# State-space layer with a LoRA feed-forward: mask differences on VectorE, and convolution ahead of the mask

**Profile.** One profiled execution on the slowest core, in us unless ns is written; L12 is line 12 of the kernel. 1 busy time (PEld: TensorE's weight loads), 2 busy tenths in 40 slices (PEclk: granted clock), 3 DMA queues, 4 the chain that ended last, 5 costly groups with the idle time before them and its releaser, 6 DMA issues.

```text
span 4395.7 us, 69488 instructions; the slowest of 8 cores (4368.5 to 4395.7 us)
## 1 busy us (share of the span) xinstructions
PE 4243.2 (97%) x21344; PEld 1950.8 (44%) x21344; DVE 2113.2 (48%) x3480; ACT 1409.5 (32%) x2461; POOL 1581.1 (36%) x1521
## 2 busy tenths in 40 slices
PE   6999999999999999999999689999999999999996
PEld 3444444444444444444444234444444444444442
DVE  0255666666656666666564354433332333233344
ACT  0034554554545545555553121112221212110000
POOL 1023433443333333443433211114442444334455
PEclk9999999999999999999999899999999999999998
DMA  9757666666666666666534867757775777568885
GB/s 161 152 108 121 117 126 119 120 126 124 115 125 129 118 119 127 123 117 126 119 87 92 193 181 198 202 168 245 241 244 165 233 228 242 180 218 265 249 277 193
DMA packets 480741, 724.51 MB, mean 165 GB/s; under 512 B 204056, under 2 KB 322968, under 8 KB 448600
## 3 DMA queue, kind: packets, MB, share of 16 engines
q1 hardware_dynamic: 395368, 424.97, 35.6%
q0 software_dynamic: 20496, 177.63, 24.7%
q10 hardware_dynamic: 64512, 117.47, 7.2%
HBM read 667.85 MB, written 250.61 MB: 209 GB/s over the span
## 4 chain that ended last, share of the span: by engine, by line
PE 87%; DMA 6%; SPq 3%; DVE 2%; issue 1%; POOL 1%; ACT 1%; DVEq 0%; POOLq 0%; another core or an unknown queue 0%; ACTq 0%
PE PS L721 45%; PE PS L808 37%; SPq L521 2%; DMA AR<-AR 2%; PE PS L766 1%; DMA AR<-wu_bf 1%; DMA AR<-xt 1%; DMA out_fm<-AR 1%; PE PS L787 1%; PE PS L780 1%; PE PS L803 1%; PE PS L774 1%; DVE AR L1042 0%; DVE AR L1188 0%; PE PS L829 0%
## 5 line engine op out<-in xcount | busy, mean ns | idle before, releaser
L721 PE MATMUL PS<-AR 128*128 128x512 bf16 x10240 | 2259.0, 380 | 30.7 <-DMA AR<-xt 25.3
L808 PE MATMUL PS<-AR 128*128 128x512 bf16 x8192 | 1812.6, 381 | 45.3 <-DVE AR L1108 36.8
L721 PEld LDWEIGHTS PS<-AR 128*128 128x128 bf16 x10240 | 1002.7, 98 | 1226.7 <-issue 39.4
L808 PEld LDWEIGHTS PS<-AR 128*128 128x128 bf16 x8192 | 803.4, 98 | 1031.5 <-issue 79.4
L1321 POOL TENSOR_TENSOR AR<-AR 128x512 f32<-128x512 f32 x248 | 361.4, 1457 | 1093.7 <-ACT AR L944 1093.7
L1042 DVE SCALAR_TENSOR_TENSOR AR<-AR 128x256 f32<-128x256 bf16 x1152 | 613.1, 542 | 162.4 <-ACT AR L851 77.7
L1139 DVE TENSOR_TENSOR AR<-PS,AR 128x512 f32<-128x512 f32 x256 | 177.1, 692 | 1027.4 <-PE PS L808 1027.2
L944 ACT ACTIVATE AR<-AR 128x512 f32<-128x512 f32 x256 | 161.3, 630 | 1196.5 <-DVE AR L1139 1166.6
L1295 POOL TENSOR_TENSOR AR<-AR 128x512 f32<-128x512 f32 x128 | 161.9, 1265 | 878.6 <-DVE AR L1085 876.8
L980 DVE CAST AR<-PS 128x512 bf16<-128x512 f32 x320 | 219.9, 687 | 410.9 <-PE PS L721 410.2
L1057 DVE TENSOR_SCALAR AR<-PS 128x512 f32<-128x512 f32 x256 | 165.0, 686 | 361.0 <-PE PS L766 361.0
(11 more groups left out here) (110 smaller groups left out, 2201.1 us busy)
## 6 DMA issues: line engine op xcount, KB each, us to landing
AR<-win_t POOLq DMA_DIRECT2D x80, 1024.0 KB, 11.7
AR<-wu_bf SPq DMA_DIRECT2D x72, 1024.0 KB, 6.2
AR<-wo_bf SPq DMA_DIRECT2D x64, 1024.0 KB, 5.8
wo_bf<-wout_t POOLq DMA_DIRECT2D x32, 1024.0 KB, 17.3
wu_bf<-wup_t POOLq DMA_DIRECT2D x32, 1024.0 KB, 16.0
AR<-xt SPq DMA_DIRECT2D x128, 256.0 KB, 5.1
r_sp<-AR ACTq DMA_DIRECT2D x128, 256.0 KB, 5.4
AR<-r_sp SPq DMA_DIRECT2D x128, 256.0 KB, 6.1
```

The source lines that it names most:

```text
L721: mm = e.matmul(ps[0:128, 0:TT], wtile(i)[:, dc * 128:(dc + 1) * 128], xsl(it, dc), start=(dc == 0), stop=(dc == 31))
L808: mm = e.matmul(ps[0:128, 0:TT], w2(tile_of[G], dc), ysl(tt, dc), start=(dc == 0 and mat == 0), stop=(dc == 31))
```

**Old kernel.**

| what | value |
|---|---|
| time of the profiled execution | 4397.56 us (span 4395.7) |
| fastest time measured | 4395.3 us |
| spans of the 8 cores | 4368.5 to 4395.7 us, clock 0.986 to 0.988 |
| TensorE, VectorE, ScalarE, GpSimd busy | 97%, 48%, 32%, 36% |
| L766 mask matmuls, 400 to 2300 us | 230 records, 379 ns each |
| L721 projection matmuls | 10240, 380 ns each (they overlap) |
| L1057 VectorE: min of a mask half | 686 ns |
| L1042 VectorE: convolution pass, three per tile | 542 ns |
| L980 VectorE: eviction of a projection block | 687 ns |
| L1065 VectorE: 128x128 scores times triangle | 0.28 us |
| L1073 VectorE: mask product, two | 0.87 us |
| L900, L893, L851 ScalarE: exponential, SiLU, tap | 625, 413, 590 ns |
| L893 ScalarE: table loads | 127, 1283 ns each |
| L774, state matmul, of two successive units | 1208.07 and 1224.76 us |
| all DMA | 724.51 MB, mean share of the 16 DMA engines 0.65 in mid-stage |

**Task.**

```python
proj = x @ in_proj_w.T                     # gate | hbc (x, B, C) | dt
xBC  = silu(causal_conv4(hbc))             # 6144 channels
dt_p = softplus(dt + dt_bias); A = -exp(A_log)
# 64 heads of 64 channels, 8 groups with a B and a C of 128 each
state = state * exp(dt_p * A) + (dt_p * x) (outer) B      # over the tokens
y     = state . C + x * D
y     = y * rsqrt(mean(y^2 over a group) + eps) * norm_weight * silu(gate)
h1    = layernorm(x + y @ out_proj_w.T)
out   = layernorm(h1 + h1 @ W_up.T + lora_of_best_expert(h1))   # 4 experts, rank 8
```

**Patch.** The rows of L go to DRAM in f32, one row of 1024 values (8 heads times 128 tokens) per unit, and are read back replicated over the 128 partitions, three buffers deep. VectorE subtracts each partition's own L (a column of the table, which gets a fifth part) and takes the minimum with 0, per head, in place: eight operations of 128x128 f32 in place of two of 128x512 out of PSUM. ScalarE takes its exponential from that buffer. The matmuls, their operands and the zeroed patterns go. In the list of steps the three convolutions of a unit, at t + 3, 4, 5 before, stand at t - 1, t, t + 1, their transposes at t + 0.3 and on, and the load of the convolution's input at t + 5.5 in place of t + 0.5. Where a step of the unit has the same time as a convolution, the unit's comes first.

```diff
-            steps.append((t + 1.5, 1, ("mv", u + 2)))
+            steps.append((t + 1.5, 1, ("lb", u + 2)))
...
-            steps += [(t + 3 + 1.0 * k, 1, ("conv", (kb + 1) * 6 + u % 2 * 3 + k)) for k in range(3)]
-            steps += [(t + 4.3 + 1.0 * k, 1, ("tr", (kb + 1) * 6 + u % 2 * 3 + k)) for k in range(3) if u % 2 * 3 + k < 5]
+            steps += [(t - 1 + 1.0 * k, 1, ("conv", (kb + 1) * 6 + u % 2 * 3 + k)) for k in range(3)]
+            steps += [(t + 0.3 + 1.0 * k, 1, ("tr", (kb + 1) * 6 + u % 2 * 3 + k)) for k in range(3) if u % 2 * 3 + k < 5]
         if u % 2 == 0 and kb + 2 < NKB:
-            steps.append((t + 0.5, 1, ("hb", kb + 2)))
+            steps.append((t + 5.5, 1, ("hb", kb + 2)))
...
+            elif kind == "lb":
                 u, = n
                 if u == 0:
-                    e.wait_ge(d_mvw, 16 * 40)
...
+                    e.wait_ge(d_lst, 16 * 8)
+                if u >= 3:
+                    e.wait_ge(AA.sem, AA.at(u - 3, "e1"))
+                e.dma_start(lb[u % 3], bass.AP(l_sp, u * 1024, [[0, 128], [1, 1024]])).then_inc(d_lb[u % 3], 16)
...
# TensorE, step A
-                e.wait_ge(d_mv[u % 2], 32 * (u // 2 + 1))
-                for jb in range(2):
-                    if u > 0:
-                        e.wait_ge(VA.sem, VA.at(u - 1, f"min{jb}"))
-                    e.matmul((PSC, PSD)[jb][0:128, 0:512], st[u % 2], mv[u % 2][:, jb * 512:(jb + 1) * 512],
-                             start=True, stop=True).then_inc(PA.sem, 1)
...
# ScalarE, step B
-                    e.activation(m_w[jb], dm_w[jb], AF.Exp).then_inc(AA.sem, 1)
+                    e.activation(m_w[jb], lb[u % 3][:, jb * 512:(jb + 1) * 512], AF.Exp).then_inc(AA.sem, 1)
...
# VectorE, step A
+                g, c = u // NCH, u % NCH
+                if c == 0:
+                    e.wait_ge(d_tab[g % 2], 16 * (g // 2 + 1))
+                e.wait_ge(d_lb[u % 3], 16 * (u // 3 + 1))
                 for jb in range(2):
-                    e.wait_ge(PA.sem, PA.at(u, f"m{jb}"))
-                    if u > 0:
-                        e.wait_ge(AA.sem, AA.at(u - 1, f"e{jb}"))
-                    e.tensor_scalar(dm_w[jb], (PSC, PSD)[jb][:, 0:512], 0.0, None, ALU.min).then_inc(VA.sem, 1)
+                    for j in range(4 * jb, 4 * jb + 4):
+                        d = lb[u % 3][:, j * 128:(j + 1) * 128]
+                        i = e.tensor_scalar(d, d, l_col(c, g, j), 0.0, ALU.subtract, ALU.min)
+                    i.then_inc(VA.sem, 1)
```

More of the change, by code:

```diff
@@ L17 @@
 O_HL = O_PH
-O_TAB = O_PH + 4096
+O_LB = (O_PH, O_PH + 4096, O_PH + 39552)
 O_HBC = O_PH + 8192
@@ L27 @@
 O_YXD = O_PH + 35456
-O_DM = O_PH + 39552
 O_MW = O_PH + 43648
@@ L35 @@
 O_C = O_PH + 58880
-O_MV = 212736
-O_ST = O_MV + 4096
-O_XT2 = O_ST + 512
+O_TAB = 212736
+O_XT2 = O_TAB + 5120
 ARENA_F32 = 55232
@@ L97, in build_mamba @@
     cst_in = din("cst_in", 128, 512)
-    mv_in = din("mv_in", 32, 1152)
     hbc_sp = dint("hbc_sp", CONV, L, BF16)
-    mv_sp = dint("mv_sp", NCH * 8 * 16, 1024, BF16)
-    st_sp = dint("st_sp", NCH * 8 * 16, 128, BF16)
-    tab_sp = dint("tab_sp", 4 * 128, 8 * GW, F32)
+    l_sp = dint("l_sp", NCH * 8, 1024, F32)
+    tab_sp = dint("tab_sp", 5 * 128, 8 * GW, F32)
     gate_sp = dint("gate_sp", II, L, BF16)
@@ L170, in build_mamba, with l_col @@
     O_A2 = O_T[7] + 4096
-    t_a2 = f32v(O_A2, 512)
+    t_a2 = f32v(O_A2, 256)
     def heads_rep(byte):
         return f32ap(byte, [[8, 8], [0, NCH], [1, 8]])
-    mv = [bfv(O_MV + 2048 * i, 1024) for i in range(2)]
-    st = [bfv(O_ST + 256 * i, 128) for i in range(2)]
-    mvz = bfv(O_HBC, 2048)
+    l_fm = f32v(O_HL, 2048, 0, 64)
+    lb = [f32v(b, 1024) for b in O_LB]
     def tab_rep(q, c, g):
-        return f32ap(O_TAB + (g % 2) * 16 * GW + (q * GW + c * 8) * 4, [[1, 8], [0, 64]])
+        return f32ap(O_TAB + (g % 2) * 20 * GW + (q * GW + c * 8) * 4, [[1, 8], [0, 64]])
+    def l_col(c, g, j):
+        return f32v(O_TAB + (g % 2) * 20 * GW + (4 * GW + c * 8 + j) * 4, 1)
     def d_rep(g):
@@ L204, in build_mamba @@
     yxd = [f32v(O_YXD + 2048 * i, 512) for i in range(2)]
-    dm_w = [f32v(O_DM + 2048 * i, 512) for i in range(2)]
     m_w = [bfv(O_MW + 1024 * i, 512) for i in range(2)]
@@ L256, in build_mamba @@
     d_wdt, d_tst = sem("d_wdt"), sem("d_tst")
-    d_mvw, d_mvc = sem("d_mvw"), sem("d_mvc")
-    d_mv = [sem(f"d_mv{i}") for i in range(2)]
-    g_mv = sem("g_mv")
+    d_lst = sem("d_lst")
+    d_lb = [sem(f"d_lb{i}") for i in range(3)]
     d_wx = [sem(f"d_wx{i}") for i in range(3)]
@@ L290, in build_mamba @@
     d_tr = [sem(f"d_tr{i}") for i in range(2)]
-    PA = Steps(sem("p_a"), "sc m0 m1")
+    PA = Steps(sem("p_a"), "sc")
     VA = Steps(sem("v_a"), "min0 min1 scg scm0 scm1")
@@ L371, in build_mamba @@
     steps += [(t_first + 7.3 + k, 1, ("tr", k)) for k in range(5)]
-    steps += [(t_tab - 2, 1, ("mvz",)), (t_tab + 20.5, 1, ("mvw",)), (t_tab + 24.5, 1, ("mv", 0)), (t_tab + 24.6, 1, ("mv", 1))]
+    steps += [(t_tab + 20.5, 1, ("lst",)), (t_tab + 24.5, 1, ("lb", 0)), (t_tab + 24.6, 1, ("lb", 1))]
     for u, t in enumerate(t_unit):
@@ L539, in sync_prog @@
                 e.wait_ge(AB.sem, AB.at(0, "ed"))
-                for q, t in enumerate((t_dtp, t_eL, t_eS, t_s1)):
+                for q, t in enumerate((t_dtp, t_eL, t_eS, t_s1, t_L)):
                     e.dma_start(rows(tab_sp, 8 * GW, q * 128, 128, 0, 8 * GW), t).then_inc(d_tst, 16)
[L542 to L547, removed]
+            elif kind == "lst":
@@ L548, in sync_prog @@
                 e.wait_ge(v_hl, NCH // 4)
                 for g in range(8):
[L550 to L558, removed]
+                    e.dma_start(bass.AP(l_sp, g * NCH * 1024, [[128, 8], [1024, NCH], [1, 128]]),
+                                bass.AP(ar32, g * 8 * ARENA_F32 + O_HL // 4, [[ARENA_F32, 8], [128, NCH], [1, 128]])
+                                ).then_inc(d_lst, 16)
+            elif kind == "lb":
@@ L570, in sync_prog @@
                 if g == 0:
-                    e.wait_ge(d_tst, 64)
+                    e.wait_ge(d_tst, 80)
                 elif g >= 2:
@@ L574, in sync_prog @@
                     e.wait_ge(GY.sem, GY.at((g - 1) * NCH - 1, "stm"))
-                e.dma_start(f32ap(O_TAB + g % 2 * 16 * GW, [[GW, 4], [1, GW]]),
-                            bass.AP(tab_sp, g * GW, [[8 * GW, 128], [128 * 8 * GW, 4], [1, GW]])).then_inc(
+                e.dma_start(f32ap(O_TAB + g % 2 * 20 * GW, [[GW, 5], [1, GW]]),
+                            bass.AP(tab_sp, g * GW, [[8 * GW, 128], [128 * 8 * GW, 5], [1, GW]])).then_inc(
                                 d_tab[g % 2], 16)
@@ L595, in sync_prog @@
                     e.wait_ge(v_conv, 6 * (kb - 1))
-                else:
-                    e.wait_ge(d_mvw, 16 * 8)
                 if kb % NBG == 0:
@@ L745, in pe_prog @@
                 for q in range(4):
-                    mm = e.matmul(PSF[0:128, q * 128:(q + 1) * 128], t_a2[:, q * 128:(q + 1) * 128], triu,
+                    mm = e.matmul(PSF[0:64, q * 128:(q + 1) * 128], t_a2[:, q * 64:(q + 1) * 64], triu,
                                   start=True, stop=True)
@@ L752, in pe_prog @@
                 kb, xo = u // 2, c % 2 * 128
[L753 to L756, removed]
                 e.wait_ge(a_conv, 6 * (kb + 1))
@@ L1017, in dve_prog @@
                     e.wait_ge(v_hl, k)
[L1018 to L1021, removed]
+                e.tensor_copy(f32ap(O_A2, [[64, 4], [8, 8], [1, 8]]),
                               f32ap(O_T[4] + k * 128, [[8, 4], [GW, 8], [1, 8]])).then_inc(v_a2, 1)
@@ L1025, in dve_prog @@
                 e.wait_ge(p_lfm, k + 1)
[L1026 to L1029, removed]
+                e.tensor_copy(l_fm[:, k * 512:(k + 1) * 512], PSF[0:64, 0:512]).then_inc(v_hl, 1)
             elif kind == "conv":
@@ L1050, in dve_prog @@
                 u, = n
-                if u == 0:
-                    e.wait_ge(d_tst, 64)
+                g, c = u // NCH, u % NCH
+                if c == 0:
+                    e.wait_ge(d_tab[g % 2], 16 * (g // 2 + 1))
+                e.wait_ge(d_lb[u % 3], 16 * (u // 3 + 1))
                 for jb in range(2):
-                    e.wait_ge(PA.sem, PA.at(u, f"m{jb}"))
-                    if u > 0:
-                        e.wait_ge(AA.sem, AA.at(u - 1, f"e{jb}"))
-                    e.tensor_scalar(dm_w[jb], (PSC, PSD)[jb][:, 0:512], 0.0, None, ALU.min).then_inc(VA.sem, 1)
+                    for j in range(4 * jb, 4 * jb + 4):
+                        d = lb[u % 3][:, j * 128:(j + 1) * 128]
+                        i = e.tensor_scalar(d, d, l_col(c, g, j), 0.0, ALU.subtract, ALU.min)
+                    i.then_inc(VA.sem, 1)
             elif kind == "B" or kind == "C":
@@ L1066, in dve_prog @@
                     e.wait_ge(VA.sem, VA.at(u, "scg"))
-                    if c == 0:
-                        e.wait_ge(d_tab[g % 2], 16 * (g // 2 + 1))
                     if u >= 2:
@@ L1216, in pool_prog @@
```

(1 more changed line is left out.)

**Estimate beforehand.** TensorE, busy 598.4 of 600 us, sets the pace in the projection stage; dropping the mask matmuls gains at most 56 us (4340), waits of 25 to 65 us take back roughly that: likeliest 4375 us, range 4336 to 4460.

**Effect.** Run time went up by 7.2%.

The change made the kernel slower: the ratio to the kernel before is 1.0716, with a 95% interval of 1.0697 to 1.0734 (medians 4708.9 and 4394.8 us), some 314 us more. In some executions the cores of one half of the chip run at a lower clock; medians given here can hold such disturbed executions, the ratios do not, and of the kernel that keeps the mask matmuls and takes only the new order one undisturbed time came out, beside two executions with four undisturbed cores each, at 4663 to 4695 us.

The account below looks back on a forecast made before the run.

Parts of the forecast that it names:

- what the mask matmuls are worth on TensorE: Projection stage: the pair of mask matmuls holds TensorE 0.44 us per unit; removing it gains 56 us over 128 units.
- the loop: From a unit's state matmul through VectorE and in-order ScalarE: 15.3 us before evictions, against TensorE's period of 16.2 us.
- waits of 0.2 to 0.5 us per unit on average, 25 to 65 us: TensorE's expected waits in the projection stage, taking back roughly the gain from the removed mask matmuls.
- The evictions: Finished blocks in VectorE's queue: 0.69 us each, 2.2 per unit, some of which must wait for TensorE.
- The eight mask operations: On VectorE, eight small passes replace two of 0.65 us; estimated at 1.6 to 2.2 us.
- the first convolution: Term of the loop, after VectorE's three state passes and before its SiLU: 1.7 us.
- The way in which the forecast let the time go slower: Evictions hold back the first convolution in most units; the loop takes 17.6 us, giving 4520 us.
- slower by over 2%: Outcome class of the whole kernel's time, given a chance of 0.14.
- no limit: DMA: the replicated rows add 67 MB, no limit at the 16 engines' share of 0.65.

**Why the prediction was wrong.**

**Main cause.** The new order of work, with the convolutions ahead of the mask, cost 7%. With the mask matmuls kept on TensorE and only the convolutions, transposes and input loads moved to their new times, the kernel took 4702.8 us, as long as with the whole change (4708.9), beside 4393.8 before. With the masks on VectorE and the old order it stood at 0.9988 (0.9954 to 1.0021) of before. The three moves were not tried one by one; that the convolutions are the ones that matter rests on the runs below and on the waits: for the input load ScalarE waited only 12.7 us from 400 to 2200 us.

**Right: what the mask matmuls are worth on TensorE.** The forecast took 0.44 us per unit, the distance of their starts on the timeline, and so 56 us. With them left out and nothing else changed the ratio was 0.9876, 54 us of 4394.

**Right in kind: the loop.** The forecast named it: ScalarE, served in order, takes SiLU, norm, SiLU, exponentials, SiLU, with four table loads per unit in place of two, and the third convolution stands between the mask products. With the mask's exponential replaced by a plain copy, and so two table loads per unit, the kernel took 160 us less, 1.25 us per unit; with the third convolution behind the mask some 121 us less.

**Wrong: the size of the loop and of the waits.** The step that failed is "waits of 0.2 to 0.5 us per unit on average, 25 to 65 us", which were to take back roughly the gain. From 400 to 2200 us TensorE stood idle for 201.6 us (1598.38 busy of 1800) against 7.8 before (1792.22 busy). Units came every 19.0 us (100 in 1900) where they came every 16.5 (115 in 1900). With 95 units in the stretch the idle time is 2.1 us per unit, against 0.1. TensorE's busy time per unit went from 16.4 us to 16.8, though the mask matmuls, 0.44 us, were gone; 16.8 over the 16.0 that would be left is 5% more, as the granted clock of 0.95 for 1.00 has it. So of the 2.5 us by which a unit grew, 2.0 are waits and 0.8 the low clock, less 0.4 for the matmuls. Times 128 units, 2.5 us is 320 us, near the 314 measured. Three terms were missing or too small:

- The low clock was left out altogether. The granted clock was 1.00 before and 0.94 to 0.96 after; behind one wait of 5.42 us, weight loads came 0.43 us apart, at the lower level of 1.2 GHz, for some 4 us, and then 0.21 us apart again.
- The evictions (a finished projection block copied out of PSUM by VectorE) were named but priced only as busy time and short waits. In one unit an eviction waited 2.96 us for TensorE and held back the state pass and all behind it. In all, evictions waited 131.5 us for TensorE from 400 to 2200 us. That TensorE, itself late and at the low clock, delayed the next eviction in turn is read from the timeline and was not tried by itself.
- VectorE's terms grew. The eight mask operations took 4.04 us in the same unit, not 1.6 to 2.2, and the second convolution, behind them, kept its SiLU waiting 1.18 us; the first convolution took 2.41 us, not 1.7. What the longer mask work alone cost is not shown: with the new order and the mask's two short passes of before the kernel was as slow.

The way in which the forecast let the time go slower, evictions holding back the first convolution in most units, was the right mechanism; its loop of 17.6 us and its 4520 us fell short of the 19.0 us and 4709 us measured, and slower by over 2% had a chance of only 0.14.

**How far each part goes.** Table loads and the convolution inside the mask are not all of it. With the three convolutions side by side ahead of the mask, two table loads per unit, the ratio was still 1.0401: the norm of the unit before and the exponentials stand behind three convolutions which an eviction can hold. By this run the loss falls in two: some 140 us went with the lacing of convolutions into norm, mask and products, and some 175 us stay while they stand ahead of them. The input load was at its new time in this run too, and ScalarE waited 34.3 us for it from 400 to 2200 us; what part of the 175 us that is, is not shown.

**Where the 54 us went without the new order.** With the masks on VectorE and the old order TensorE was 97.7% busy from 400 to 2200 us, short of the 99.7% of the kernel without mask matmuls (1793.99 of 1800). It waited 38.6 us for GpSimd's products of transposed inputs, and the transposes landed after 6.0 us for 3.8, with the DMA share at 0.81 for 0.65: the forecast that the replicated rows are "no limit" looked at the share of the engines alone. It left out the queue: before the longest of these waits, 11.8 us, the load of the replicated rows held SyncE for 7.77 us at its issue, and the transposes stood behind it in SyncE's order. How much of the rest is due to the replicated rows, and how much to the longer work of VectorE, was not tried; this stays open.

**What to carry to other kernels.**

When a step moves ahead in a list that every engine serves in order, walk one whole loop from the bottleneck engine back to itself, with everything that stands in each queue, evictions that wait for the bottleneck too; the loop of this case, worked out at 15.3 us without evictions against a period of 16.2, turned out at 19.0. Look at the order of the queue that issues the transfers as well as at the share of the DMA engines. Look for table loads wherever functions of different tables come to alternate. And price the waits of TensorE at more than their length where the profile shows the granted clock falling behind them.

**What the runs showed of the hardware.**

**Operations of VectorE beside GpSimd.** The same eight 128x128 f32 operations of the mask took 1.65 us with GpSimd's array operations away, 4.04 us beside three of its operations in the kernel after, and 5.39 us beside five of its operations with the old order, where the longest single operation took 4.98 us, for a median of 0.37. With the three convolutions together ahead of the mask:

```profile
1224.15 1.65 DVE L1023 TENSOR_SCALAR AR<-AR 128x128 f32<-128x128 f32 x8
```

With the masks on VectorE and the old order:

```profile
1201.87 5.39 DVE L1023 TENSOR_SCALAR AR<-AR 128x128 f32<-128x128 f32 x8
...
1202.75 1.04 POOL L1220 TENSOR_TENSOR AR<-AR 128x512 bf16<-128x512 bf16 x1
...
1203.75 1.04 POOL L1221 TENSOR_TENSOR AR<-AR 128x512 bf16<-128x512 bf16 x1
```

The Trainium skill, in "SBUF — State Buffer", section "Who interferes with whom", has VectorE and GpSimd share a pair of ports, for which a `tensor_scalar` in a two-port mode contends: whoever issues first keeps the pair for the whole instruction, and the other is blocked. The trace agrees in direction, with 1.65 us alone and 4.04 to 5.39 us beside GpSimd; which mode the operations ran in, it does not show.

**The clock behind a wait.** In the kernel after, TensorE's weight loads for the projection following the 5.42 us wait:

```profile
1202.18 0.15 PEld L702 LDWEIGHTS PS<-AR 128*128 128x128 bf16 x1 [0.28 <-issue]
1202.61 0.15 PEld L702 LDWEIGHTS PS<-AR 128*128 128x128 bf16 x1 [0.28 <-issue]
1203.04 0.15 PEld L702 LDWEIGHTS PS<-AR 128*128 128x128 bf16 x1 [0.28 <-issue]
...
1205.94 4.42 PEld L702 LDWEIGHTS PS<-AR 128*128 128x128 bf16 x21 [0.20 <-issue]
```

They are 0.43 us apart where 40 matmuls took 8.80 us, 0.22 each, in the kernel before. From 1205.94 us on, 21 of them took 4.42 us, 0.21 each.

**A table load's price.** On the timeline of the kernel after the load at 1216.51 is followed by the exponentials at 1217.80, 1.29 us on. Leaving out the mask's exponential, and with it two loads per unit, shortened the kernel by 1.25 us per unit; that is not the price of a load by itself, since waits and clock changed too. The Trainium skill, in "ScalarE: Activation LUTs", section "What ACT_TABLE_LOAD costs", gives 1283 ns and a drain of about 1380 ns with it for every switch; the first figure agrees with the rows here, the drain does not show in them.
